# VectorE's sums of the second quarter's squares, in step eleven of each pair in place of step nine

## The chip, the cores and the metric

The kernel runs on one core of one Trainium2 chip. The metric is the device time of one execution in microseconds (us), the median of several runs. Engines are named as in the profile: PE is TensorE (its matmuls; PEld its weight loads), DVE is VectorE, ACT is ScalarE, POOL is GpSimd and SP is the engine that only issues transfers.

## The reference, cut to what matters

The program is a chain of four residual layers on x, which has 16 sequences of 256 tokens with 2048 features. Only the second, a feed-forward layer, holds the change:

```
x = x + attention(layernorm(x), ctx)
x = x + W . layernorm(x) + b + lora(layernorm(x))        # 2048 x 2048, the FFN
x = x + channel_attention(layernorm(x), ctx)             # masks: top 60% of ctx
x = x + experts(layernorm(x))
```

The layernorm of the third layer needs, for each token, the mean of the squares of the second layer's result. These are "the squares" of the change.

## The kernel before

The second layer is `ffn_phase`. Sequences are handled two at a time: a *pair* is 512 tokens, and there are eight pairs (0 to 7). Features lie on the 128 partitions, so a pair is a tensor of 16 tiles of 128 x 512, which fall into four quarters of four tiles (`NCH` = 4, `CK` = 4).

For each pair PE computes 16 output tiles, one for each *step* `o`. A tile is 48 matmuls of 128 x 512 (weights and activations are each split in a high and a low fp16 part, line 1065) and two correction matmuls (lines 1105 and 1106); after the latter the tile is complete. Four PSUM banks hold the tiles in a ring (`RING` = 4): before PE begins tile `o` it waits until DVE has *taken* tile `o - 4`. DVE takes a tile with two instructions in `take`: it multiplies the bank by the row factors (L1720) and adds bias and residual into x in SBUF (L1722, which raises `x2_ok`).

Every engine runs its own hand-written list of steps 0 to 15; nothing reorders it, and the engines meet only at semaphores. In a step DVE does, in this order, the features of the previous pair (L1695 and L1701, steps 4 to 11), its take, and a part of the search for the masks of the third layer. That search works on groups of four tiles and repeats every four steps: `moments` (L1583, step 0 of four), moves of a guessed threshold (`move_guess`, L1593 and L1596), `select` and `picks` (L1611 to L1634, steps 0 and 1), `mark` (L1647, step 2). After each move ACT counts how many elements lie above the new guess, with eight instructions (`count`, L1284); the next move waits for that count.

The sums of squares go as follows. When the four tiles of quarter `c` are taken, ACT squares them into the one buffer `sq` (`square`, L1210; at ACT's steps 4, 8, 12 and 14). DVE adds the four squared tiles into `red3` in `chunk_sums`: one addition of 128 x 1024 (L1480) and two of 128 x 512 (L1488 and L1490; for quarter 0 one, L1485). ACT may not square the next quarter before DVE has raised `part_ok` for this one. PE reads `red3` in the next pair, after its tile 3.

At the end of a pair ACT converts the next pair's x to fp16 (`high`, L1218, ACT's step 12), a quarter at a time, each as soon as PE has finished tile 15's reading of that quarter. From each, DVE (`low_parts`, L1496) or POOL (L1015) computes the low part, and PE starts the next pair. POOL also scales x of the previous pair (L1007) and issues the loads of the context.

Where `chunk_sums` stands in DVE's step (lines 1763 to 1768; `mask_second` holds the move of the guess that ends steps 0 and 1 of four):

```
if is_last(i) and o == 12:
    chunk_sums(i, 2)
elif o in SUMS3 and not (is_last(i) and o > 12):
    chunk_sums(i, SUMS3[o])
for im, sm, um, om in masked[:1]:
    mask_second(im, om)
```

Of the kernel before, what the change touches and what calls it, by code (L numbers as in the profile page):

```python
# [779 lines left out]
def ffn_phase(nc, x1, x1_squares, w_split, w_sums, w_cols, loraT, bias, gateT, gate_b, ctxT, ident_d, xn3, rows3, means3, masks, feat, keep, bad, flag, gate_tiles, gate_in, conv_w, gamma, beta, x_first, c_first, x_in_first, c_in, sums_out):  # L780
# [49 lines left out]
    with stack:  # L830
# [72 lines left out]
        NORM3 = {2 + 2 * c: c for c in range(NCH)}  # L903
        FEAT = 4
        POOL_LOW = 2
        SUMS3 = {7: 0, 9: 1, 13: 2, 15: 3}
        AHEAD, BEFORE = 2 * GT, GT + 2

        def pairs(eng, pair, tail):
# [522 lines left out]
        def _(dve):  # L1432
# [43 lines left out]
            def chunk_sums(i, c):  # L1476

                at = NCH * i + c
                dve.wait_ge(sq_ok, at + 1)
                dve.tensor_tensor(sq[:, 0:2, :], sq[:, 0:2, :], sq[:, 2:4, :], ALU.add).then_inc(fold_ok, 1)  # L1480
                dve.wait_ge(fold_ok, at + 1)
                if c == 0:
                    if least(i, 1):
                        dve.wait_ge(st3_mm, i)
                    dve.tensor_tensor(red3[:], sq[:, 0, :], sq[:, 1, :], ALU.add).then_inc(part_ok, 1)  # L1485
                else:
                    dve.wait_ge(part_ok, at)
                    dve.tensor_tensor(red3[:], red3[:], sq[:, 0, :], ALU.add).then_inc(sqsum_ok, 1)  # L1488
                    dve.wait_ge(sqsum_ok, (NCH - 1) * i + c)
                    dve.tensor_tensor(red3[:], red3[:], sq[:, 1, :], ALU.add).then_inc(part_ok, 1)  # L1490
# [249 lines left out]
            def step(i, s, u, o):  # L1740
# [22 lines left out]
# [5 lines that stand above are left out]
# [750 lines left out]
def autocorrelation_lora_ffn_channel_attention_experts(nc, t):  # L2518
# [16 lines left out]
    with stack:  # L2535
        feat, bad, flag = sb("feat", [P, 4, NB, D // P]), sb("bad", [P, 1]), sb("flag", [1, 1], mybir.dt.int32)
        att = sb("att", [P, 2, 2, NB, D // P // 2])
        cw, gm, bt, ident = sb("cw", [P, 14]), sb("bn_g", [P, 1]), sb("bn_b", [P, 1]), sb("ident3", [P, P])
        gate_in = sem("kb_in")
        gate_tiles = cw, gm, bt, ident  # L2540
        x_in = [sem(f"x1_in0_{c}") for c in range(4)]
        c_in = [sem(f"c_in{n}") for n in range(8)]
        sums_out = [sem(f"sums_out{p}") for p in range(2)]
        with nc.sbuf_tensor("x_first", [P, D // P, 2 * L], FP32) as x_first, nc.sbuf_tensor("c_first", [P, 8, 2 * L], FP32) as c_first, \
                nc.sbuf_tensor("x1_squares1", [P, L], FP32) as last_squares:
            v_last = [feat[:, 2 * p:2 * p + 2, :, :].rearrange("p q b k -> p (q b k)") for p in range(2)]
            attention_phase(nc, t["x"], t["ctx"], t["xT"], dft, x1, x1_squares, t["wT"], t["w_rows"], w_split, w_sums, w_cols, t["ctx_pairs"], x_first, c_first, ident, v_last, att[:].rearrange("p a h b k -> p (a h b k)"), last_squares, x_in, c_in, sums_out)
            again = ffn_phase(nc, x1, x1_squares, w_split, w_sums, w_cols, t["loraT"], t["ffn_b"], t["gateT"], t["gate_b"], t["ctx_pairs"], t["identity"], xn3, rows3, means3, masks, feat, KEEP, bad, flag,
                              gate_tiles, gate_in, t["conv_w"], t["bn_gamma"], t["bn_beta"], x_first, c_first, x_in, c_in, sums_out)
        exact_masks_phase(nc, t["ctx_in_time"], xn3, masks, feat, again, KEEP)  # L2550
        gates_and_experts_phase(nc, feat, gate_tiles, gate_in, t["neighbours"], KEEP, xn3, rows3, means3, masks, att, t["routerT"], t["router_b"], t["expert_b"], t["out_pairs"])
# [41 lines left out]
```

## Time and profile before

| | us |
|---|---|
| median of 3 runs (lowest, highest) | 3189.43 (3189.08, 3191.49) |
| the profiled execution, its own time | 3189.48 |
| its span in the trace | 3187.7 |
| PE busy in the span | 2911.0 (91%) |
| DVE busy | 2737.9 (86%) |
| ACT busy | 2252.5 (71%) |
| POOL busy | 1581.7 (50%) |

The profiled execution's own time is 1.78 us more than its span. Busy shares are means over four layers with different limits. The feed-forward layer lies at about 1290 to 2770 us of the span; a pair takes some 187 us there. Times in rows are us from the start of the span, durations us unless marked ns.

### The profile page before, as it was taken

To read this page: it belongs to the slowest core of one execution; us is meant where nothing else is said; L and a number is where in the kernel's file an instruction comes from. 1 tells how busy PE (TensorE), PEld (TensorE's weight loads), DVE (VectorE), ACT (ScalarE), POOL (GpSimd) and SP (SyncE) were. 2 spreads that over 40 slices of the span, in tenths; PEclk is the share of its full clock that TensorE was granted. 3 is DMA by queue.
4 is the path that set the end of the run, shared out by engine and by line. 5 is a ranking of instruction groups with operands and counts; after the bars stand their busy time and mean duration, and the time that the engine had idled before them with its cause. 6 is when DMAs were issued, how large, how long until landed. Compare 5 with 4: busy or idle time off the path is not lost. (4 is left out here: it accounts for less than half of the span.)

```text
span 3187.7 us, 47981 instructions
## 1 busy us (share of the span) xinstructions
PE 2911.0 (91%) x13554; PEld 1586.1 (50%) x13554; DVE 2737.9 (86%) x7168; ACT 2252.5 (71%) x5963; POOL 1581.7 (50%) x1161
## 2 busy tenths in 40 slices
PE   5999999999999996899999999999999999738886
PEld 3666666666666663445444454444445444322322
DVE  4999999999999996776878879787887978769996
ACT  6888888888888862765766767667586766468773
POOL 5999999999999992001212121121212212016776
PEclk8999999999999998999999999999999999859998
DMA  5555555555555535354654737465473744553664
GB/s 174 185 188 167 180 174 161 181 173 160 178 178 160 177 117 173 87 163 126 177 169 136 225 110 214 131 178 163 136 225 103 206 148 132 124 194 147 247 250 162
DMA packets 272044, 532.26 MB, mean 167 GB/s; under 512 B 32664, under 2 KB 132760, under 8 KB 248992
## 3 DMA queue, kind: packets, MB, share of 16 engines
q1 hardware_dynamic: 245600, 422.17, 42.4%
q10 hardware_dynamic: 15168, 71.34, 7.9%
q0 software_dynamic: 11008, 35.66, 3.3%
q8 instruction: 108, 1.77, 0.2%
q14 instruction: 160, 1.31, 0.1%
HBM read 401.07 MB, written 128.02 MB: 166 GB/s over the span
## 5 line engine op out<-in xcount | busy, mean ns | idle before, releaser
L1065 PE MATMUL acc<-xh,wq 128*128 128x512 f16 x4096 | 1205.7, 381 | 46.3 <-DVE x_first L1722 17.1
L1065 PE MATMUL acc<-xl,wq 128*128 128x512 f16 x2048 | 758.9, 380 | 0.0
L1284 ACT ACTIVATE unused<-c_first,minus_guess 128x256 bf16<-128x256 f32 x1024 | 505.2, 494 | 268.5 <-DVE minus_guess L1596 224.5
L1065 PEld LDWEIGHTS acc<-xh,wq 128*128 128x128 f16 x4096 | 399.4, 98 | 532.9 <-DVE x_first L1722 23.3
L994 POOL DMA_DIRECT2D c_first<-ctx_pairs x120 | 66.5, 554 | 857.3 <-DVE mk L1647 846.9
L1065 PEld LDWEIGHTS acc<-xl,wq 128*128 128x128 f16 x2048 | 200.8, 98 | 243.3 <-issue 2.7
L444 PEld LDWEIGHTS bu<-m_iz,zf 128*128 128x128 f32 x2048 | 278.9, 191 | 50.3 <-issue 35.6
L444 PE MATMUL bu<-m_iz,zf 128*128 128x128 f32 (+2 forms) x2048 | 293.0, 301 | 5.5 <-DVE zf L648 5.5
L463 PE MATMUL bx<-m_ic,pf 128*128 128x256 f32 x1024 | 236.1, 384 | 8.9 <-POOL pf L345 8.9
L463 PEld LDWEIGHTS bx<-m_ic,pf 128*128 128x128 f32 x1024 | 192.7, 193 | 34.1 <-POOL pf L345 9.7
L1266 ACT ACTIVATE unread<-cf 128x256 bf16<-128x256 f32 x256 | 106.1, 415 | 127.9 <-DVE feat_pair L1695 94.9
L1284 ACT ACTIVATION_READ_ACCUMULATOR unused<-c_first,minus_guess 128x1 f32 x1024 | 191.2, 187 | 0.0
L345 POOL TENSOR_TENSOR pf<-prod_q 128x512 f32<-128x512 f32 x128 | 160.6, 1277 | 32.8 <-DVE prod_q L713 31.7
L404 PE MATMUL by<-w_fold,m_e 128*128 128x512 f32 x256 | 128.3, 624 | 51.4 <-DVE w_fold L750 51.4
L281 POOL TENSOR_TENSOR zf<-prod_e 128x1024 f32<-128x1024 f32 x62 | 146.7, 2366 | 31.4 <-DVE prod_e L642 31.1
L2101 POOL TENSOR_TENSOR ost<-x,a 128x1024 f32<-128x1024 f32 x64 | 149.4, 2365 | 11.2 <-ACT a L2325 11.2
L281 POOL TENSOR_TENSOR zf<-prod_o 128x1024 f32<-128x1024 f32 x62 | 146.5, 2363 | 0.0
L404 PE MATMUL by<-ce,m_e 128*128 128x512 f32 x256 | 122.2, 600 | 20.1 <-POOL ce L321 20.1
L2107 POOL TENSOR_TENSOR sq<-sq 128x1024 f32<-128x1024 f32 x32 | 75.5, 2361 | 129.2 <-DVE c_parts L2481 67.9
L2281 ACT ACTIVATE gc<-mk,att 128x256 f32<-128x256 uint8 x256 | 128.9, 587 | 2.3 <-DVE att L2387 2.1
L1284 ACT ACTIVATE signs<-c_first,minus_guess 128x256 bf16<-128x256 f32 x256 | 126.0, 493 | 5.9 <-DVE minus_guess L1596 5.9
L1007 POOL TENSOR_TENSOR x_first<-x_first,r 128x1024 f32<-128x1024 f32 x32 | 75.3, 2354 | 106.6 <-ACT r L1256 102.9
(359 smaller groups left out, 6975.9 us busy)
## 6 DMA issues: line engine op xcount, KB each, us to landing
wq<-w_split SPq DMA_DIRECT2D x512, 256.0 KB, 3.2
c_first<-ctx SPq DMA_DIRECT2D x64, 512.0 KB, 7.4
xt<-xT SPq DMA_DIRECT2D x64, 512.0 KB, 5.9
x_pairs<-xo SPq DMA_DIRECT2D x64, 512.0 KB, 3.3
c_first<-ctx_pairs POOLq DMA_DIRECT2D x128, 256.0 KB, 4.8
x<-xn_pairs SPq DMA_DIRECT2D x32, 1024.0 KB, 5.4
out_pairs<-ost SPq DMA_DIRECT2D x32, 1024.0 KB, 5.1
x_first<-x SPq DMA_DIRECT2D x15, 2048.0 KB, 8.4
```

The source lines that it names most:

```text
L281: pool.tensor_tensor(out, v[:, :, 0, :], v[:, :, 1, :], ALU.add).then_inc(added, 1)
L345: pool.tensor_tensor(pf[(k - AFTER_F) % 2][:, a, :], pq[:, 2 * a, :], pq[:, 2 * a + 1, :], ALU.add).then_inc(p_sum, 1)
L404: mm = pe.matmul(out[:, m, :], mats[:, m, :], src[:, first if m == 0 else 1, :], start=True, stop=True)
L444: mm = pe.matmul(bu[:, j // 2, (j % 2) * L + c0:(j % 2) * L + c1], zf[s][:, a, j * P:(j + 1) * P], m_iz[:, a, c0:c1], start=a == 1 and j % ...
L463: mm = pe.matmul(bx[:, j // 2, (j % 2) * L:(j % 2 + 1) * L], pf[s][:, a, j * P:(j + 1) * P], m_ic[:, a, :], start=a == 0, stop=a == TT - 1)
L1007: pool.tensor_tensor(v, v, r3[:].unsqueeze(1).broadcast_to([P, 2, T]), ALU.mult).then_inc(xn3_ok, 1)
L1065: return pe.matmul(acc[b][:], ws[(WQ * o + k // CK) % WR][:, k % CK, a, :], x[:, k, :], start=start, stop=False)
L1266: act.activation(unread[:, 0, :], cf[n % 4][:], ACT.Copy, accum_out=fp[:, 1, n % 2, n // 2:n // 2 + 1]).then_inc(csum_ok, 1)
L1284: act.activation(signs[:, u // 2, t] if n == COUNTS - 1 else unused[u % 2][:], ct[k % CR][:, t], ACT.Sign, bias=guess[q % 2][:, u:u + 1], ...
L2101: pool.tensor_tensor(ost[c][:, h % CH * HK:(h % CH + 1) * HK, :], xr[s][:, h * HK:(h + 1) * HK, :], a1[s][:].unsqueeze(1).broadcast_to([P, ...
L2107: pool.tensor_tensor(v[:, 0:HK, :], v[:, 0:HK, :], v[:, HK:CK, :], ALU.add).then_inc(half_ok, 1)
L2281: g = act.activation(gc[c][:, k - c * CK, t], mk[s][:, k, t], ACT.Identity, bias=att[:, 1, k % 2, bass.ds(b, 1), k // 2], scale=att[:, 0, ...
```

## The change

The table `SUMS3` gives DVE's step for each quarter. Quarter 1's three additions move from the end of step 9 (behind `select` and `picks`, ahead of a move of the guess) to the end of step 11 (behind the take of tile 11). No instruction is added or removed, and no wait's value changes.

```
         FEAT = 4
         POOL_LOW = 2
-        SUMS3 = {7: 0, 9: 1, 13: 2, 15: 3}
+        SUMS3 = {7: 0, 11: 1, 13: 2, 15: 3}
         AHEAD, BEFORE = 2 * GT, GT + 2
```

## Rows read from the trace of the kernel before

**Rows 1.** The page: its head, and busy time of PE.

```profile
span 3187.7 us, 47981 instructions
...
PE 2911.0 (91%) x13554; PEld 1586.1 (50%) x13554; DVE 2737.9 (86%) x7168; ACT 2252.5 (71%) x5963; POOL 1581.7 (50%) x1161
```

**Rows 2.** PE's waits, 850:2900: line waited for, total us, times, longest.

```profile
PE acc L1065 <- DVE x_first L1722: 17.1, 9, 6.3
```

**Rows 3.** Timeline of PE around tile 14 of pair 2: start, duration, [idle before].

```profile
1805.64 0.38 PE L1106 MATMUL acc<-ar_b,aug_b 128*128 128x512 f16 x1
1808.03 0.61 PE L1065 MATMUL acc<-xh,wq 128*128 128x512 f16 x2 [2.01 <-DVE x_first L1722]
...
1818.62 0.38 PE L1106 MATMUL acc<-ar_b,aug_b 128*128 128x512 f16 x1
...
1829.41 0.38 PE L1106 MATMUL acc<-ar_b,aug_b 128*128 128x512 f16 x1
```

**Rows 4.** Timeline of PE: ends of tiles 13 and 14, pairs 1, 3, 4, 5, 6.

```profile
1619.49 0.38 PE L1106 MATMUL acc<-ar_b,aug_b 128*128 128x512 f16 x1
1632.16 0.38 PE L1106 MATMUL acc<-ar_b,aug_b 128*128 128x512 f16 x1
...
1992.25 0.38 PE L1106 MATMUL acc<-ar_b,aug_b 128*128 128x512 f16 x1
2007.07 0.38 PE L1106 MATMUL acc<-ar_b,aug_b 128*128 128x512 f16 x1
...
2180.42 0.38 PE L1106 MATMUL acc<-ar_b,aug_b 128*128 128x512 f16 x1
2195.07 0.38 PE L1106 MATMUL acc<-ar_b,aug_b 128*128 128x512 f16 x1
...
2368.81 0.38 PE L1106 MATMUL acc<-ar_b,aug_b 128*128 128x512 f16 x1
2381.55 0.38 PE L1106 MATMUL acc<-ar_b,aug_b 128*128 128x512 f16 x1
...
2554.92 0.38 PE L1106 MATMUL acc<-ar_b,aug_b 128*128 128x512 f16 x1
2567.55 0.38 PE L1106 MATMUL acc<-ar_b,aug_b 128*128 128x512 f16 x1
```

**Rows 5.** Timeline of DVE in pair 2, end of step 9 to take of tile 10.

```profile
1800.63 1.22 DVE L1480 TENSOR_TENSOR sq<-sq 128x1024 f32<-128x1024 f32 x1
...
1802.60 0.69 DVE L1490 TENSOR_TENSOR red<-red,sq 128x512 f32<-128x512 f32 x1
1803.21 0.16 DVE L1593 SCALAR_TENSOR_TENSOR off<-above,slope 128x8 f32<-128x8 f32 x1
...
1807.22 0.75 DVE L1722 SCALAR_TENSOR_TENSOR x_first<-acc,bcol,x_first 128x512 f32<-128x512 f32 x1
```

**Rows 6.** Timeline of ACT in pair 2: counts, then the first fp16 quarter.

```profile
1800.09 0.19 ACT L1284 ACTIVATION_READ_ACCUMULATOR unused<-c_first,minus_guess 128x1 f32 x1
1803.61 0.51 ACT L1284 ACTIVATE unused<-c_first,minus_guess 128x256 bf16<-128x256 f32 x1 [3.33 <-DVE minus_guess L1596]
...
1821.63 1.91 ACT L1218 ACTIVATE xh<-xr 128x2048 f16<-128x2048 f32 x1 [1.64 <-PE acc L1065]
```

**Rows 7.** Timeline of DVE in pair 2: take of tile 12, first low part.

```profile
1818.28 0.75 DVE L1722 SCALAR_TENSOR_TENSOR x_first<-acc,bcol,x_first 128x512 f32<-128x512 f32 x1
1823.57 2.29 DVE L1496 TENSOR_TENSOR xl<-xr,xh 128x2048 f16<-128x2048 f32 x1 [4.54 <-ACT xh L1218]
```

**Rows 8.** Busy time in 1994.70:1998.90 (tile 14, pair 3): width, engines, PEclk, DMA.

```profile
1994.70:1998.90 4.20, 4.10 (x12) 1.52 (x13) 4.17 (x24) 3.86 (x19) 1.80 (x4) 0.59 0.32 93
```

**Rows 9.** Timeline of DVE in pair 2, step 7: one form twice.

```profile
1765.30 0.42 DVE L1701 CUSTOM_DVE_ANT_0 sf<-xr,cf 128x256 f32<-128x256 f32 x1
...
1765.64 2.82 DVE L1701 CUSTOM_DVE_ANT_0 sf<-xr,cf 128x256 f32<-128x256 f32 x1
```

**Rows 10.** Timeline of POOL in pair 2, its two low parts.

```profile
1828.87 8.10 POOL L1015 TENSOR_TENSOR xl<-xr,xh 128x2048 f16<-128x2048 f32 x2 [16.32 <-ACT xh L1218]
```

More of the change, by code:

```diff
@@ L905, in ffn_phase @@
         POOL_LOW = 2
-        SUMS3 = {7: 0, 9: 1, 13: 2, 15: 3}
+        SUMS3 = {7: 0, 11: 1, 13: 2, 15: 3}
         AHEAD, BEFORE = 2 * GT, GT + 2
```

## The prediction, made before the changed kernel was run

> **What bounds the kernel now.** I read the page first: PE is busy for 2911.0 us of a span of 3187.7 [rows 1]. In the feed-forward layer it hardly stops, so the question there is not how much DVE works but whether PE ever waits for it. The view of PE's waits answers that. Apart from the start of the layer PE waits for one thing, the add that ends a take (L1722): 17.1 us in nine waits for one of the two x buffers [rows 2]; the odd pairs' buffer has a row like it. PE's timeline then shows where in a pair these waits fall. A complete tile shows as its last correction matmul, L1106. With PE unhindered these are 10.79 us apart: from 1818.62 to 1829.41, tiles 14 and 15 of pair 2 [rows 3]. From tile 13 to tile 14 it is 12.98 us (1805.64 to 1818.62), and the row between shows why: tile 14's first matmul stood 2.01 us for a take. By the ring that is the take of tile 10.
>
> So in this stretch the chain that ends last runs through DVE: whatever DVE does ahead of the take of tile 10 delays PE's tile 14. DVE's timeline shows what that is: the three sums of quarter 1, from 1800.63 until the move of the guess at 1803.21, that is 2.58 us, then features, then the take, which ends at 1807.97 (1807.22 + 0.75) [rows 5]. PE starts 0.06 us later.
>
> **The change, part by part.** *What is taken out of step 9.* Three instructions, 2.58 us of DVE. Does all behind them come forward by 2.58 us? The next instruction is the move of the guess, which waits for ACT's count. That count ended at 1800.28 (1800.09 + 0.19) [rows 6]; DVE would now arrive at 1800.63, 0.35 us after it, so this wait does not bite. ACT itself stood 3.33 us for that move, until 1803.61 [rows 6]; its next count comes forward with DVE, and 0.75 us of its standing is left. From there to the take of tile 10 DVE and ACT follow from that move and shift as a block. The tile to be taken is ready long before: PE ends tile 13 at 1806.02 (1805.64 + 0.38), three tiles of 10.79 us past tile 10. The take then ends at 1805.39, which is 0.63 us before PE is done with tile 13. The wait at tile 14 is gone, and not merely shorter.
>
> *What that is worth.* For each pair, the time from L1106 of tile 13 to that of tile 14, less the 10.79 us. Pair 2: 12.98, so 2.19 us [rows 3]. Pairs 1, 3, 4, 5 and 6: 12.67, 14.82, 14.65, 12.74 and 12.63, so 1.88, 4.03, 3.86, 1.95 and 1.84 us [rows 4]. Together 15.75 us. The first and the last pair have no such wait, since one has no features of a previous pair and the other no thresholds left to search, and give nothing.
>
> Pairs 3 and 4 lose twice what the others do, and the granted clock says why. In the 4.2 us after pair 3's wait it was 0.59 of full speed [rows 8], so most of that stretch ran at 1.2 in place of 2.4 GHz; at full clock the same work takes 0.59 x 4.2 = 2.5 us, 1.7 us less. Against the mean of the other four pairs (1.97 us) pairs 3 and 4 lose 2.07 and 1.90 us more, 3.96 together. Both low stretches begin when a wait of about 2 us ends, so I let them go with the waits. Should PE lose them at some other place all the same, the gain is 15.75 - 3.96 = 11.79 us: the lower end of this term. The Trainium skill (TensorE: Matmul & The Clock Gate, section "HAM oscillation — how this bites in real kernels") describes waits for data that let the clock fall, so that the next work starts slowly. By that rule the two stretches go, 15.75 us; by the four pairs whose equal waits had no low stretch, the two could be chance, 11.79 us. The trace agrees only in two of six cases.
>
> *What is put into step 11.* The same three sums, the same sizes, from and to SBUF as before, no transfer among them. They stand behind the take of tile 11 and ahead of step 12's moments and take of tile 12. All between 1800.63 and that take at 1818.28 [rows 7] is DVE work without a break that is only put into another order, so the sums end, and the take of tile 12 starts, when they did. Behind that take DVE waits 4.54 us for ACT's first fp16 quarter, until 1823.57 [rows 7]. That wait is the cover; with PE earlier by 2.19 us, 2.35 us of it is left. The wait that the sums can impose is ACT's: the square of quarter 2 needs `part_ok`. On ACT's list it comes behind the four conversions, of which the first starts at 1821.63 [rows 6], after the take at 1818.28 and so after the sums. It costs nothing; without this order ACT would stand for at most the 2.58 us.
>
> *Whether an earlier end of tile 15 is of use.* ACT's first conversion waits 1.64 us for PE's tile 15 [rows 6], and ACT is ready for it 2.58 us earlier; PE comes 2.19 us earlier, so PE still sets its start. From it follow the low parts, the next pair's first tiles and, on DVE, the moves and takes behind the first low part. The load of the last quarter of x is issued by ACT ahead of the conversions and comes forward with ACT's step. SP's weight loads are released by PE's own progress, and POOL's context loads by the marks of step 10, which are also earlier. So a pair starts earlier by what the pairs before have saved.
>
> *The sum.* The profiled execution took 3189.48 us, 1.78 more than its span and 0.05 more than the median of 3189.43. Without the 15.75 us it takes 3173.73.
>
> **The rivals.** *The clock falls elsewhere.* The waits go, the low stretches come back after some shorter wait that stays. For it: four of six waits show no low stretch. Against: both in question begin exactly at such a wait. 3189.48 - 11.79 = 3177.7 us.
>
> *The wait moves instead of going.* DVE comes to the move in step 9 with 0.35 us to spare. If ACT's counts or features hold DVE up in steps 10 and 11 so that the take of tile 10 comes only half as much earlier (1.3 us), about 0.9 us of each wait of 2 us stays; with one low stretch left as well that is 6 x 0.9 + 2.0 = 7.4 us lost of the gain, 3181 us. If the take does not move at all, nothing changes: 3189.5. Against: ACT's own standing before that count, 3.33 us, is longer than the shift.
>
> *The sums grow in their new place.* A DVE instruction can be much longer beside POOL's work: the same form took 0.42 us and then 2.82 [rows 9], 2.4 more. If each of the three sums grew so, DVE would lose 7.2 us in step 11, of which 2.35 are covered; the other 4.85 us would delay the low parts in each of six pairs, 29 us, for 3173.7 + 29 = 3203 us, slower than before. To eat the whole gain it needs 15.75 / 6 = 2.6 us past the cover, sums longer by about 5 us. Against: POOL's first computation behind them starts at 1828.87 after 16.32 us without any [rows 10], more than 12 us after the sums begin, and 2.19 us less changes nothing. The Trainium skill (SBUF — State Buffer, section "Who interferes with whom") has a rule that such a sum, with two inputs in SBUF, is blocked while POOL reads SBUF. The trace agrees in step 7; by that rule the sums in step 11 keep their length as long as POOL has no computation there.
>
> **How the numbers follow.** What this kernel's measurement can tell from no change is about 0.2%, 6.4 us. The full gain (3172 to 3175.5) gets 0.66; the clock falling elsewhere (3175.5 to 3179.5) 0.18; the wait that moves in part or whole (3179.5 to 3190) 0.12, of which 0.05 lies under 3183 and 0.07 within 0.2%; the longer sums 0.03; more than the sum, 0.01. So faster 0.90, same 0.07, slower 0.03. I predict 3173.7 us. The range is 3172.0 to 3179.5 us: the first two cases, 0.84, with the bounds of the clock's term and some 1.7 us to the fast side for the scatter of the runs (2.4 us between lowest and highest).
>
> **What would show it right or wrong.** Right: L1106 of tiles 13 and 14 10.79 us apart in pairs 1 to 6, no wait for L1722 there; the waits at tile 11, released by the take of tile 7, unchanged; the granted clock full after tile 13; the sums 2.58 us behind the take of tile 11; ACT's first conversion still released by PE. Wrong: a wait for L1722 left at tile 14; DVE standing for ACT's count in step 9 or 10; the first low part without a wait for ACT; low clock at another place; a longer way from tile 15 to the next pair's first tile.

## The result, and the profile after

The changed kernel takes 3176.39 us (median of 6 runs, 3174.95 to 3177.27), beside 3190.77 us before (6 runs): a ratio of 0.9954, 95% interval [0.9944, 0.9964], or 14.4 us less. The forecast was 3173.7 us in a range of 3172.0 to 3179.5. The profiled execution took 3174.95 us, 14.53 less than the one before.

The page's head and the engines' busy times, and PE's waits for a take in the stretch of [rows 2], one row for each of the two x buffers:

```profile
span 3173.2 us, 47989 instructions
...
PE 2905.4 (92%) x13554; PEld 1586.3 (50%) x13554; DVE 2738.9 (86%) x7168; ACT 2251.8 (71%) x5963; POOL 1581.3 (50%) x1161
```

```profile
PE acc L1065 <- DVE x_first L1722: 11.2, 8, 6.1
PE acc L1065 <- DVE xr L1722: 8.3, 7, 1.8
```

Before, the first row was 17.1 us [rows 2] and the second this one:

```profile
PE acc L1065 <- DVE xr L1722: 13.2, 9, 2.2
```

So PE stands 10.8 us less for takes, 10.4 of them in pairs 1 to 6. The rest of the gain there is busy time of PE, 3.9 us less with the same matmuls, mostly because in two places before they ran at a low clock (below). DVE's and ACT's busy times hardly moved. PE's timeline of pair 2, tiles 13 and 14, shows where the standing is gone (start, duration; compare [rows 3]):

```profile
1803.31 0.38 PE L1106 MATMUL acc<-ar_b,aug_b 128*128 128x512 f16 x1
...
1814.10 0.38 PE L1106 MATMUL acc<-ar_b,aug_b 128*128 128x512 f16 x1
```

They are 10.79 us apart, 12.98 before, with no standing row between them. DVE's timeline of the same pair shows the cause and the cover (compare [rows 5, 7]):

```profile
1798.00 0.16 DVE L1593 SCALAR_TENSOR_TENSOR off<-above,slope 128x8 f32<-128x8 f32 x1
...
1802.00 0.75 DVE L1722 SCALAR_TENSOR_TENSOR x_first<-acc,bcol,x_first 128x512 f32<-128x512 f32 x1
...
1811.00 1.22 DVE L1480 TENSOR_TENSOR sq<-sq 128x1024 f32<-128x1024 f32 x1
...
1812.98 0.69 DVE L1490 TENSOR_TENSOR red<-red,sq 128x512 f32<-128x512 f32 x1
1813.59 1.63 DVE L1583 BATCH_NORM_STATS2 st<-c_first 128x6 f32<-128x128 f32 x8
...
1815.86 0.75 DVE L1722 SCALAR_TENSOR_TENSOR x_first<-acc,bcol,x_first 128x512 f32<-128x512 f32 x1
1819.05 2.29 DVE L1496 TENSOR_TENSOR xl<-xr,xh 128x2048 f16<-128x2048 f32 x1 [2.44 <-ACT xh L1218]
```

The take of tile 10 ends at 1802.75, and PE ends tile 13 at 1803.69 (1803.31 + 0.38): 0.94 us to spare. The sums have their old length in the new place, 2.59 us (from 1811.00 until the next instruction starts at 1813.59), and DVE still stands 2.44 us for ACT behind them, where it stood 4.54.

Over the whole trace, from the end of tile 15 of pair 0 to that of pair 6, the time fell from 1121.35 to 1106.90 us, 14.45 of the 14.5 us by which the span is shorter. Tile 14 gave 15.25 of them (the six excesses over 10.79 us were 15.75 and are 0.50). Tile 10 gave back 1.03 (its excesses in pairs 1 to 6 were 0.45 and are 1.48), and 0.2 more came from the way from tile 15 to the next pair's first tile. The waits at tile 11, released by the take of tile 7, are unchanged (8.40 and 8.38 us in all). The stretches outside nearly cancel: 0.92 us less up to the end of pair 0, 0.28 more in pair 7, 0.59 more behind it.

### The profile page after: what moved, and what is told of

The parts are those of the page before. It is cut to its first block and busy times, and to the rows that moved or that the text cites. A ratio compares the mean times of both kernels' runs of the same rounds, so it can differ in the third digit from the quotient of the medians.

```text
span 3173.2 us, 47989 instructions
## 1 busy us (share of the span) xinstructions
PE 2905.4 (92%) x13554; PEld 1586.3 (50%) x13554; DVE 2738.9 (86%) x7168; ACT 2251.8 (71%) x5963; POOL 1581.3 (50%) x1161
```

## The experiments

Eight kernels, each timed in five rounds against the kernel before, which had a median of 3191.62 us in the first four's session and 3191.66 in the last four's. None leaves out a part of the computation; e4 and e8 add four additions to each pair. "Wait at tile 14" is the time between L1106 of tiles 13 and 14 less 10.79 us, so it holds what a low clock costs as well; "standing" is the idle time alone. Each trace is of one execution.

**e1: the sums in step 9, behind the move.** Is it ACT's standing for the move that cost time, or DVE's lateness at the take?

```
-                elif o in SUMS3 and not (is_last(i) and o > 12):
+                elif o in SUMS3 and o != 9 and not (is_last(i) and o > 12):
                     chunk_sums(i, SUMS3[o])
                 for im, sm, um, om in masked[:1]:
                     mask_second(im, om)
+                if o == 9:
+                    chunk_sums(i, 1)
```

> The sums stay in step 9 but stand behind the move of the guess, so that ACT's count no longer waits for them while the take of tile 10 still does. Theory (DVE's work ahead of the take of tile 10 is what PE's tile 14 waits for): nothing won, 3188 to 3193 us, a wait of about 2 us at tile 14 in pairs 1 to 6. Rival (ACT's standing of 3.33 us for the move was what cost time): the gain of the change, 3175 to 3178 us.

3186.34 us, ratio 0.9987 [0.9978, 0.9996]. Two timelines of pair 2, ACT's count and PE's tile 14:

```profile
1799.47 0.51 ACT L1284 ACTIVATE unused<-c_first,minus_guess 128x256 bf16<-128x256 f32 x1 [0.75 <-DVE minus_guess L1596]
```

```profile
1806.24 0.61 PE L1065 MATMUL acc<-xh,wq 128*128 128x512 f16 x2 [1.77 <-DVE x_first L1722]
```

ACT stands 0.75 us in place of 3.33 [rows 6], as short as the move of the sums can make it, and PE stands nearly as long as before. So ACT's wait was not what cost time. The run is 1.7 us under the expected range, and the trace shows two small reasons. The waits at tile 14 are 1.65, 1.95, 2.11, 4.17, 1.71 and 1.60 us: 0.24 less in each undisturbed pair, because the sums now fill the gap between the move and the features that wait for it (in pair 2 the two start 0.31 us apart before, and 0.08 us lie between the move and the sums here). And only one of the six is followed by a low clock, not two. Together the six waits are 13.19 us, 15.75 before.

**e2: one addition in step 9, two in step 11.**

```
-            def chunk_sums(i, c):
+            def fold_chunk(i, c):
                 at = NCH * i + c
                 dve.wait_ge(sq_ok, at + 1)
                 dve.tensor_tensor(sq[:, 0:2, :], sq[:, 0:2, :], sq[:, 2:4, :], ALU.add).then_inc(fold_ok, 1)
+            def chunk_sums(i, c):
+                at = NCH * i + c
+                if c != 1:
+                    fold_chunk(i, c)
                 dve.wait_ge(fold_ok, at + 1)
...
+                elif o == 9:
+                    fold_chunk(i, 1)
                 elif o in SUMS3 and not (is_last(i) and o > 12):
```

> Only the first of the three additions (128 x 1024, 1.22 us) stays in step 9; the other two go to step 11. Theory: the take of tile 10 comes 1.3 us earlier in place of 2.6, so each of the six waits of about 2.0 us shrinks to about 0.7 us and no longer lets the clock fall: 3176.4 + 6 x 0.7 = about 3180.6 us (3179 to 3182.5). Rival (half of the work gives half of the gain, the clock's part too): about 3183 us. Rival (it is the release of the square buffer that counts): 3176 us.

3178.96 us, ratio 0.9966 [0.9952, 0.9979], at the lower end of the expected range. The waits at tile 14 are 0.43, 0.73, 0.66, 0.79, 0.49 and 0.38 us, 3.48 together (4.2 expected), and no clock falls behind them. PE's timeline of pair 2:

```profile
1805.05 0.61 PE L1065 MATMUL acc<-xh,wq 128*128 128x512 f16 x2 [0.56 <-DVE x_first L1728]
```

Two of the three additions have left step 9, 1.33 of the 2.58 us (1801.88 to 1803.21 before), and PE stands 0.56 us in place of 2.01, 1.45 less: the standing shrinks by about as much as DVE's work ahead of the take. The total alone (3178.96) would hardly tell this from the rival in which the release of `sq` counts (3176); the waits that are left do.

**e3: the sums in step 10.** `SUMS3 = {7: 0, 10: 1, 13: 2, 15: 3}`.

> The sums at the end of step 10, behind the take of tile 10 and ahead of the take of tile 11. Theory: the take of tile 10 is as free as in the changed kernel; the take of tile 11 comes 2.6 us later than there, and PE's tile 15 has about 3.9 us to spare for it: same as the changed kernel, 3174.5 to 3178 us. Rival (step 11 is the place with slack on DVE, any earlier one costs): 3180 to 3190 us.

3177.08 us, ratio 0.9955 [0.9941, 0.9969], the changed kernel's time; the waits at tile 14 add up to 0.01 us. Step 11 has no merit of its own; what counts is to stand behind the take of tile 10.

**e4: other work in the place that the sums left.**

```
+        pad_ok = sem("pad_ok")
...
+            def stand_in(i, s):
+                out = cut[:].rearrange("p b t -> p (b t)")
+                for n in range(4):
+                    if n or least(i, 1):
+                        dve.wait_ge(pad_ok, 4 * i + n)
+                    dve.tensor_tensor(out, xr[s][:, n, :], xr[s][:, n + 1, :], ALU.add).then_inc(pad_ok, 1)
+                dve.wait_ge(pad_ok, 4 * (i + 1))
...
+                elif o == 9:
+                    stand_in(i, s)
                 elif o in SUMS3 and not (is_last(i) and o > 12):
```

> The changed kernel, with four additions of 128 x 512 that compute nothing of use (about 2.9 us of DVE, into a scratch tile) at the place in step 9 that the sums have left. Theory: only DVE's time ahead of the take counts, so the waits come back and are 0.3 us longer than before: 3189 to 3195 us. Rival (what counts is the sums themselves, their buffer and their semaphores): 3175 to 3178 us.

3194.75 us, ratio 1.001 [1.0001, 1.0019]. The waits are back: 3.84, 4.20, 2.20, 4.16, 2.18 and 2.15 us. Neither `sq` nor its semaphores are needed for them; 2.9 us of other DVE work do the same.

**e5 and e6: the take ahead of the features, with the sums in step 11 and in step 9.** Both have this edit; e5 puts it into the changed kernel, e6 into the kernel before.

```
+                early = FEAT <= o < FEAT + KT // 2
+                if early:
+                    take(i, s, o)
                 if not first(i):
                     trail(i, 1 - s, u, o)
                 for im, sm, um, om in masked[:1]:
                     mask_begin(im, om)
-                if (o <= 12 or is_last(i)) and not (first(i) and o == 0):
+                if not early and (o <= 12 or is_last(i)) and not (first(i) and o == 0):
                     take(i, s, o)
```

> The changed kernel, and in steps 4 to 11 the take stands ahead of the previous pair's features in place of behind them. Theory (PE loses exactly what DVE does ahead of a take past the ring): the waits that are left go as well, at tile 11 (1.40 us in each of six pairs, 8.4), at tile 10 (about 0.5 in all) and at tiles 8 to 10 of the last pair (about 4.7): 3176.4 - 13.6 = about 3163 us (3160 to 3166). Rival (with 4 us less of PE's time in a pair DVE or ACT becomes the bound at the end of a pair): 3168 to 3176 us.

> The kernel before (sums in step 9), with the take ahead of the features in steps 4 to 11. Theory: the take of tile 10 comes 2.8 us forward past its features, which is more than the 2.6 us of the sums, so where the sums stand no longer matters: the same as with the sums in step 11 and the take first, about 3163 us (3160 to 3167). Rival (step 9 is a bad place for the sums in itself): 14 us slower than that run, about 3177 us.

e5: 3161.84 us, ratio 0.9908 [0.9892, 0.9923], faster than the kernel before and the changed one. e6: 3165.19 us, 0.9917 [0.9903, 0.993]. In e5's pairs 1 to 6 PE stands for no take at all. Waits of PE and then of ACT between 1457 and 2570 us (line waited for, total us, times, longest), first of e5:

```profile
PE ps_g L1148 <- DVE low_rest L1572: 0.5, 1, 0.5
```

```profile
ACT xh L1218 <- PE acc L1065: 21.8, 25, 2.3
```

and of e6:

```profile
PE ps_g L1148 <- DVE low_rest L1572: 3.1, 4, 1.1
PE acc L1065 <- DVE x_first L1722: 0.5, 2, 0.3
```

```profile
ACT xh L1218 <- PE acc L1065: 6.6, 11, 0.7
```

With the take first the place of the sums is worth 3.4 us, not 14.4 (and the runs of e5 and e6 overlap by 1 us). It is not quite nothing, as the theory had it. From the end of tile 15 of pair 0 to that of pair 6 the traces differ by 3.23 us. Of these, 0.9 are short waits left at tile 14 in pairs 2 and 4 (the row of L1722), since the sums in step 9 still stand ahead of the take of tile 10. Another 2.4 lie between tile 15 and the next pair's first tile: in e6 the sums still hold the move and so ACT, ACT is no longer always ready when PE ends tile 15 (6.6 us of standing in place of 21.8), and PE stands 3.1 us at the start of the next pairs for token factors (L1148) that DVE finishes late. That the one leads to the other is read from these rows, and no run separates it.

**e7: the sums in step 8.** `SUMS3 = {7: 0, 8: 1, 13: 2, 15: 3}`.

> The sums at the end of step 8, ahead of the takes of tiles 9 and 10. Theory: they are still ahead of the take of tile 10, so its wait stays (a little of it moves to tile 13): 3187 to 3193 us. Rival (step 9, with two selections, picks and features, is where DVE is overfull, and any neighbour is better): 3176 to 3183 us.

3188.46 us, ratio 0.9992 [0.9983, 1.0001]: within the noise the time of before. PE's timeline of pair 2 shows that a little of the wait has moved to tile 13:

```profile
1795.30 0.60 PE L1065 MATMUL acc<-xh,wq 128*128 128x512 f16 x2 [0.22 <-DVE x_first L1722]
...
1807.89 0.61 PE L1065 MATMUL acc<-xh,wq 128*128 128x512 f16 x2 [1.62 <-DVE x_first L1722]
```

Step 9 was no worse a place than step 8; both are ahead of the take of tile 10.

**e8: the sums and the stand-in, both in step 9.** The kernel before, with e4's `stand_in` behind the sums.

> The kernel before, with the four useless additions (2.9 us of DVE) behind the sums in step 9. Theory: each of the six waits at tile 14 grows from about 2.0 to 4.9 us, 3190.8 + 6 x 2.9 = 3208 us if the granted clock falls after two of them as before, and 3 to 8 us more if it falls after all six: 3206 to 3217 us. Rival (DVE's lateness is absorbed in the rest of the pair): 3191 to 3200 us.

3219.06 us, ratio 1.0086 [1.0072, 1.01], 2 us above the expected range. PE's timeline of pair 2, and busy time of the 4.2 us behind the wait in pairs 1, 2 and 4 (the number before the last two is the granted clock):

```profile
1817.07 1.04 PE L1066 MATMUL acc<-xh,wq 128*128 128x512 f16 x2 [4.58 <-DVE x_first L1732]
```

```profile
1625.20:1629.40 4.20, 4.20 (x10) 1.46 (x11) 4.18 (x22) 3.86 (x17) 1.94 (x4) 0.50 0.31 86
1817.10:1821.30 4.20, 4.20 (x10) 1.47 (x11) 4.18 (x22) 3.86 (x17) 1.94 (x4) 0.50 0.32 92
...
2200.70:2204.90 4.20, 4.20 (x12) 1.55 (x13) 4.20 (x22) 3.86 (x17) 1.97 (x4) 0.59 0.30 82
```

PE stands 4.56 to 5.10 us in each of pairs 1 to 6, and each time the clock is low behind it (0.50 to 0.59). The excesses at tile 14 add up to 42.7 us; the standing is 28.3 of them.

## Why the prediction was right

*What bounds the stretch.* The take of tile 10 did release PE's tile 14, through the ring. e4 shows that other DVE work of that length ahead of it brings the wait back, e7 that an earlier place is no better, e3 that the first place behind the take is enough, and e2 that the wait shrinks with the work.

*What is taken out of step 9.* DVE did shift as a block as far as the take of tile 10: from the move to the last add of that take it is 4.00 us in pair 2, 4.01 before, and DVE did not stand for the count in step 9. ACT did not shift quite as forecast: 1.15 us of its standing was left, not 0.75, with the issue of a load ahead of its count that took 1.52 us, 0.46 before. Behind the take DVE then stood some 0.2 us for ACT's count in step 10 in pairs 2, 5 and 6 (in pair 2 the next move starts at 1802.88, the take ended at 1802.75; it starts 0.88 us after the take's last add, 0.67 before). The prediction had named this as a sign of being wrong; it comes after the take that PE waits for, so it cost PE nothing.

```profile
1798.80 0.51 ACT L1284 ACTIVATE unused<-c_first,minus_guess 128x256 bf16<-128x256 f32 x1 [1.15 <-DVE minus_guess L1596]
```

```profile
1802.88 0.17 DVE L1593 SCALAR_TENSOR_TENSOR off<-above,slope 128x8 f32<-128x8 f32 x1
```

In pair 2 the take had 0.94 us to spare, where 0.63 was forecast. The kernel before had stood 0.46 us in this pair between two of DVE's own instructions, ahead of the sums, and the changed one did not (e3 did, and its take had 0.65 us to spare):

```profile
1786.40 0.09 DVE L1619 MATCH_VALUE_LOAD cut<-top,cut 128x8 f32 x1 [0.46 <-DVE top L1615]
```

*What that is worth.* Of the 15.75 us, 15.25 came. The 0.50 that stayed is pair 4's. PE's timeline, two rows of DVE ahead of that take, and one of ACT's queue:

```profile
2171.64 0.38 PE L1106 MATMUL acc<-ar_b,aug_b 128*128 128x512 f16 x1
2172.33 0.60 PE L1065 MATMUL acc<-xh,wq 128*128 128x512 f16 x2 [0.31 <-DVE x_first L1722]
2182.92 0.38 PE L1106 MATMUL acc<-ar_b,aug_b 128*128 128x512 f16 x1
```

```profile
2147.75 0.17 DVE L1588 SCALAR_TENSOR_TENSOR minus_guess<-slope,st 128x8 f32<-128x8 f32 x1 [0.77 <-ACT slope L1338]
...
2162.52 0.75 DVE L1623 MAX8 top<-cut 128x8 f32<-128x256 f32 x2 [0.46 <-DVE cut L1619]
```

```profile
2141.44 1.80 ACTq L1321 DMA_DIRECT2D xr<-x_pairs  x1
```

DVE stood 0.77 us for ACT and 0.46 us between two of its own instructions, 1.23 together, more than the 0.94 us to spare in pair 2. ACT was late behind the issue of a load, which took 1.80 us here and 0.33 at the same place of the kernel before; that this made it late is read from the rows, and no run shows it. The other 0.8 us that the sum did not have are of the same kind: small waits at tile 10 in pairs 1, 5 and 6, where DVE lost 0.31, 0.23 and 0.31 us within its own list. In e3, where DVE does the same up to these points, the waits at tile 14 are gone and those at tile 10 are 0.38 us in all, so they are scatter of the execution and not of the change. The term that was mis-sized is thus this one, by 1.3 us: it took every margin of the one profiled execution as it stood, and gave no price to such standings. The forecast is 2.7 us under the measured median; the other half lies in its start, the 3189.48 us of that one execution, 1.29 us under the median of the six runs.

*The clock's part.* Pairs 3 and 4 lost their low stretches with their waits. The granted clock of the changed kernel is full (1.00) in all of pairs 1 to 6; here the 4.2 us after tile 13 of pair 2:

```profile
1803.70:1807.90 4.20, 4.20 (x21) 1.90 (x20) 4.20 (x23) 3.92 (x17) 2.23 (x4) 1.00 0.98 361
```

The rival that had them fall elsewhere (3177.7 us) is nearer in the total (1.3 us off) than the forecast (2.7), and the range held both; by the time alone the choice between them was not made. The trace makes it: no low stretch came back. The price of a low stretch was a little too high in the prediction. It compared pairs 3 and 4 with the mean of the others and found 2.07 and 1.90 us, but PE also stood longer there (2.17 and 2.00 us, against 1.66 to 2.01). Beyond the standing the wait holds 1.86 us in pairs 3 and 4 and 0.17 or 0.18 in the others, so 1.7 us each are the clock's.

*What is put into step 11.* The sums kept their length beside an idle POOL (2.59 or 2.60 us in each of pairs 1 to 6); the rival in which they grow did not happen. No run puts them beside a computation of POOL. ACT's first conversion is still released by PE:

```profile
1817.11 1.91 ACT L1218 ACTIVATE xh<-xr 128x2048 f16<-128x2048 f32 x1 [1.94 <-PE acc L1065]
```

It stood 1.64 us before [rows 6] and 1.94 now; forecast was 1.64 + 2.58 - 2.19 = 2.03. An earlier end of tile 15 was of use in full: from there to the next pair's first complete tile it is 46.9 to 47.3 us in both traces. The rival in which the wait moves is refuted by the 4.00 us from the move to the take, and by the six excesses at tile 14: five are nothing.

## What to carry to other kernels

Where a ring of banks ties a matmul engine to a consumer with a hand-written list, count what the consumer does ahead of each take, and put work without a near reader behind the take that the ring waits for; the busy share of the consumer does not tell (86% before and after, 14 us apart). Better still here, put the take first in its step: e5 won another 14.6 us with the same instructions. When such a wait is removed, price it by the spacing of the tiles and not by the idle time alone, since the clock may be low behind it.

## What the runs showed of the hardware

Whether TensorE's granted clock was low behind a standing of PE went with the length of the standing. At tile 14, in the four kernels whose waits there are like those of before (before, e1, e4 and e7, one traced execution each): behind standings of 1.42 to 1.96 us it was low in none of 14 cases, behind 1.97 to 2.03 us in 2 of 6, and behind 2.17 to 2.33 us in 4 of 4; in e8, behind 4.56 to 5.10 us, in 6 of 6. By kernel that is 2 of 6 before, 1 in e1, 3 in e4 and none in e7. Behind the standings at tile 11 (about 1.2 us) and behind the last pair's at tile 8 (1.73 to 1.78 us) the clock is low in none of the eight kernels that have them. What decides near 2.0 us the rows do not show: behind 2.00 us in pair 4 before it fell, behind 2.01 us in pair 2 it did not. In e4, behind standings of 2.33 and 2.03 us (pairs 2 and 3):

```profile
1810.30:1814.50 4.20, 4.20 (x12) 1.53 (x13) 4.20 (x22) 3.86 (x17) 1.96 (x4) 0.59 0.33 92
1998.80:2003.00 4.20, 4.20 (x20) 1.89 (x21) 4.20 (x22) 3.86 (x18) 1.99 (x4) 1.00 0.42 128
```

Each low stretch (0.50 to 0.65 of full speed over 4.2 us, so mostly at 1.2 GHz) cost time on top of the standing. In the kernel before, e1 and e4 the wait is 1.86 or 1.87 us longer than the standing, of which 0.17 or 0.18 are there without a low clock too, so the clock cost 1.7 us. In e8 it is 1.86 to 3.08 us, (42.7 - 28.3) / 6 = 2.4 in the mean, so behind the longer standings the clock cost 1.7 to 2.9 us.

That price is time of PE that counts as busy: an idle time in front of a matmul does not hold it, and the spacing of finished tiles does.
